# Two stage starts of a two-layer transformer kernel: load order and buffers of the middle stage, and the experts' plan moved into routing

**Profile.** How to read it: one execution, slowest core, us unless ns; L and a number is a source line. 1 busy time by engine, 2 the same in 40 slices (tenths; PEclk the granted TensorE clock), 3 DMA queues, 4 the chain that set the end, 5 groups by cost and what they waited for, 6 DMA issues and landing times. The chain is left out here.

```text
span 3516.0 us, 59702 instructions
## 1 busy us (share of the span) xinstructions
PE 3217.7 (92%) x17236; PEld 1883.3 (54%) x17237; DVE 2323.5 (66%) x5671; ACT 1628.9 (46%) x2471; POOL 1465.6 (42%) x1848
## 2 busy tenths in 40 slices
PE   7999997998977999998799699999999874999998
PEld 3666664675653444444566333333333363788887
DVE  4656563676866888886466499999999577222222
ACT  2323322553543666666244267767767531233332
POOL 1545444445764444443366511111111066455554
PEclk8999998999997999999799799999999997999999
DMA  2000000002446434341356643333333263444442
GB/s 92 25 22 22 15 16 12 9 12 82 150 161 125 127 113 125 113 126 48 121 202 207 171 137 111 104 110 112 109 115 99 67 208 120 168 147 137 141 146 75
DMA packets 275180, 369.23 MB, mean 105 GB/s; under 512 B 46722, under 2 KB 232178, under 8 KB 275058
## 3 DMA queue, kind: packets, MB, share of 16 engines
q1 hardware_dynamic: 253042, 314.17, 27.7%
q0 software_dynamic: 18176, 50.49, 5.3%
q10 hardware_dynamic: 3840, 3.15, 0.7%
HBM read 249.17 MB, written 128.18 MB: 107 GB/s over the span
## 5 line engine op out<-in xcount | busy, mean ns | idle before, releaser
L1317 DVE TENSOR_REDUCE full_mx<-full_psS 128x1 f32<-128x512 f32 x1024 | 659.7, 687 | 76.0 <-PE full_psS L1170 73.3
L1259 ACT ACTIVATE full_pT<-full_psT 128x1024 f32<-128x1024 f32 x512 | 496.3, 1021 | 215.6 <-PE full_psT L1191 209.7
L1259 ACT ACTIVATE causal_pT<-causal_psT 128x1024 f32<-128x1024 f32 (+3 forms) x512 | 338.7, 710 | 216.3 <-PE causal_psT L1191 215.9
L1170 PE MATMUL full_psS<-full_ks,full_qs 96*128 96x512 bf16 x1024 | 356.5, 390 | 20.9 <-DMA full_ks<-parts_dram 19.0
L1384 POOL TENSOR_SCALAR_AFFINE_SELECT causal_pT<-causal_pT 128x256 f32<-128x256 f32 x512 | 205.0, 406 | 348.7 <-ACT causal_pT L1259 343.0
L1366 POOL DMA_DIRECT2D residual_dram<-x_res x64 | 36.2, 566 | 653.1 <-DMA full_qs<-full_mrow 653.1
L1191 PE MATMUL full_psT<-full_qs,full_ks 98*128 98x512 bf16 x1024 | 306.1, 380 | 0.3
L1317 DVE TENSOR_REDUCE causal_mx<-causal_psS 128x1 f32<-128x384 f32 (+1 forms) x512 | 301.1, 618 | 5.9 <-PE causal_psS L1174 3.3
L1170 PE MATMUL causal_psS<-causal_ks,causal_qs 96*128 96x128 bf16 (+3 forms) x1024 | 273.5, 310 | 22.4 <-DMA causal_ks<-parts_dram 19.4
L1170 PEld LDWEIGHTS full_psS<-full_ks,full_qs 96*128 96x128 bf16 x1024 | 98.7, 97 | 335.1 <-DVE full_mx L1317 221.9
L1202 PE MATMUL full_psO<-full_pT,full_vp 128*32 128x512 f32 x2048 | 272.8, 604 | 0.9 <-ACT full_pT L1259 0.6
(11 more groups left out here) (271 smaller groups left out, 5922.6 us busy)
## 6 DMA issues: line engine op xcount, KB each, us to landing
exp_w<-in_moe_W SPq DMA_DIRECT2D x35, 1024.0 KB, 7.1
parts_dram<-rot_parts SPq DMA_DIRECT2D x16, 1536.0 KB, 6.0
causal_qs<-parts_dram SPq DMA_DIRECT2D x384, 64.0 KB, 2.2
parts_dram<-mid_parts SPq DMA_DIRECT2D x16, 1536.0 KB, 6.0
full_qs<-parts_dram SPq DMA_DIRECT2D x384, 64.0 KB, 2.3
causal_ks<-parts_dram SPq DMA_DIRECT2D x360, 64.0 KB, 2.2
full_ks<-parts_dram SPq DMA_DIRECT2D x360, 64.0 KB, 2.7
exp_rt<-rows_dram SPq DMA_DIRECT2D x35, 260.0 KB, 3.0
```

Source lines behind the costliest of these rows:

```text
L1170: last = nc.tensor.matmul(psS[:, m, 0:seen(qt)], qs[p1][0:KS, h, qt * P:(qt + 1) * P], ks[p1][0:KS, h, 0:seen(qt)], start=True, stop=not b ...
L1259: nc.scalar.activation(pT[:, u % 2, 2 * pr:2 * pr + 2, first_q(u):T], psT[:, pr, :, first_q(u):T], ACT.Exp, scale=HD ** -0.5).then_inc(exp ...
L1317: nc.vector.reduce_max(out, scores, axis=AX.X).then_inc(max_done, 1)
```

**Old kernel.**

| what | before |
|---|---|
| median of three runs | 3517.14 us (3515.21 to 3518.5) |
| profiled execution, its own time | 3517.9 us |
| its span in the profile | 3516.0 us |
| TensorE matmul busy | 3217.7 us, 92% |
| VectorE busy | 2323.5 us, 66% |
| ScalarE / GpSimd busy | 1628.9 / 1465.6 us |
| mean granted TensorE clock | 0.957 |
| routing: last VectorE instruction (L2028) / start of the last scatter's issue (L1928) | 2966.39 / 2970.55 us |
| experts: plan complete (L2179) | 2988.17 us |
| experts: the five clearings issued (L2119) | 2983.47 to 2987.83 us |
| middle stage: TensorE's transposes of att start, b = 3 and the last | 1725.57 / 1932.0 us |

**Computes.**

```python
x = x + ga * attn_out @ w_out                       # middle stage: out projection, gated residual
h = layernorm(x) * (1 + cb) + sb                    # middle stage
q, k, v = h @ Wq + bq, h @ Wk + bk, h @ Wv + bv     # middle stage
...                                                 # full attention of q, k, v
x1 = layernorm(h + attn @ Wo + bo)                  # routing
e = remainder(floor(x1 @ router_w + router_b), 4)   # routing
y = relu(x1 @ W1[e] + b1[e]) @ W2[e] + b2[e]        # experts
out = x + gb * layernorm(x1 + y)
```

**Change tried.** In the middle stage gate and attention tile get two buffers each, with a semaphore for each buffer. The first attention tile is loaded first, then the gate, `w_out`, the second tile, and the other weights after that; TensorE waits for `w_out` alone ahead of the first projection and for the other weights ahead of the first round. The third attention transpose now stands ahead of the first transpose of h. In routing, plan and clearing of rows are put at the end of the stage; the stage gets two more small loads and a memset. The expert stage begins with the loads of the first pair's rows and weights, then come its constants, then the other pairs.

```diff
@@ output_and_qkv_phase
-        gate = sb("gate", [P, C])
-        att = sb("att", [P, J, C])
+        gate = [sb(f"gate{i}", [P, C]) for i in range(2)]
+        att = [sb(f"att{i}", [P, J, C]) for i in range(2)]
...
-            for ap, name in ((wo, "w_out"), (wq, "Wq"), (wk, "Wk"), (wv, "Wv")):
-                sp.dma_start(ap[:], d[name].rearrange("(k p) n -> p k n", p=P)).then_inc(weights, 16)
-            sp.dma_start(bv[:], d["rows"][ROWS.index("bv")].partition_broadcast(P)).then_inc(weights, 16)
-
-            def load(b):
-                if not (isinstance(b, int) and b == 0):
-                    sp.wait_ge(yg_done, b)
-                sp.dma_start(gate[:], k.mrows_dram[2, b].partition_broadcast(P)).then_inc(gate_loaded, 16)
-                sp.dma_start(att[:], k.att_dram[b]).then_inc(att_loaded, 16)
+            def load(b, p):
+                if not (isinstance(b, int) and b < 2):
+                    sp.wait_ge(yg_done, b - 1)
+                sp.dma_start(att[p][:], k.att_dram[b]).then_inc(att_loaded[p], 16)
+                sp.dma_start(gate[p][:], k.mrows_dram[2, b].partition_broadcast(P)).then_inc(gate_loaded[p], 16)
...
-            load(0)
+            load(0, 0)
+            load_weights(wo, "w_out").then_inc(w_out_loaded, 16)
+            load(1, 1)
             load_modulation(0, 0)
+            for ap, name in ((wv, "Wv"), (wq, "Wq"), (wk, "Wk")):
+                load_weights(ap, name).then_inc(weights, 16)
+            sp.dma_start(bv[:], d["rows"][ROWS.index("bv")].partition_broadcast(P)).then_inc(bv_loaded, 16)
+            load(2, 0)
             load_modulation(1, 1)
-            load(1)
-            load(2)
+            load(3, 1)
             load_modulation(2, 0)
             store_source(0, 0)
-            load(3)
...
-            pe.wait_ge(weights, 80)
-            transpose_attention(0)
+            transpose_attention(0, 0, 0)
+            pe.wait_ge(w_out_loaded, 16)
             project_out(0)
-            transpose_attention(1)
+            transpose_attention(1, 0, 1)
             project_out(1)
-            transpose_h(0)
-            transpose_attention(2)
+            transpose_attention(2, 1, 0)
+            transpose_h(0, 3)
             project_out(2)
+            pe.wait_ge(weights, 48)
             round_(0)
@@ route_phase
+            sp.dma_start(number[:], d["number"][:, 0:NT]).then_inc(plan_loaded, 16)
+            sp.dma_start(pad_ids[:], d["pad_ids"]).then_inc(plan_loaded, 16)
...
             load_source(B - 1, 1)
+
+            def clear_rows(first):
+                sp.dma_start(k.rows_dram[first, :].rearrange("(s q) c -> q s c", q=P),
+                             pad[:].unsqueeze(1).to_broadcast([P, 2, ROW])).then_inc(padded, 16)
+
+            sp.wait_ge(pads_ready, 1)
+            for e in range(NE):
+                clear_rows(bass.ds(sp.value_load(free[0:1, e:e + 1], min_val=0, max_val=k.ROWS_ALL - PAIR), PAIR))
+            clear_rows(slice(NE * k.CAP, NE * k.CAP + PAIR))
+            sp.wait_ge(plan_done, 1)
+            sp.wait_ge(padded, 16 * PADS)
...
+            nc.gpsimd.memset(pad[:], 0.0).then_inc(init, 1)
+            pool.wait_ge(init, 2)
...
             round_(rounds - 1, rest=2)
 
+            planned = [0]
...
+            dve.wait_ge(plan_loaded, 32)
+            nc.vector.tensor_copy(pad[:, ROW_ID:ROW_ID + 1].bitcast(I32), pad_ids[:])
+            nc.vector.tensor_copy(free[:], k.next_row[0:1, :]).then_inc(pads_ready, 1)
...
+            nc.vector.tensor_scalar(k.row_of[:], plan_r[:], float(NE * k.CAP), None, ALU.min).then_inc(plan_done, 1)
+            dve.wait_ge(plan_done, 1)
@@ expert_phase
-            sp.wait_ge(pads_ready, 1)
-            for e in range(NE):
-                clear_rows(bass.ds(sp.value_load(free[0:1, e:e + 1], min_val=0, max_val=k.ROWS_ALL - PAIR), PAIR))
-            clear_rows(slice(NE * k.CAP, NE * k.CAP + PAIR))
-            sp.wait_ge(plan_done, 1)
-            sp.wait_ge(padded, 16 * PADS)
-            for p in range(RING):
+            load(0, 0, 0)
+            sp.dma_start(b1[:], d["moe_b1_cols"].rearrange("p (e f) -> p e f", e=NE)).then_inc(loaded, 16)
+            sp.dma_start(b2[:], d["moe_b2_rows"].partition_broadcast(P)).then_inc(loaded, 16)
+            for n, ap in rowb.items():
+                sp.dma_start(ap[:], d["rows"][ROWS.index(n)].partition_broadcast(P)).then_inc(loaded, 16)
+            for p in range(1, RING):
                 load(p, 0, p)
```

More of the change, by code:

```diff
@@ L1438, in output_and_qkv_phase @@
         psQ = ps("psQ", [P, 2, T])
-        weights, gate_loaded, att_loaded = sem("weights"), sem("gate_loaded"), sem("att_loaded")
+        w_out_loaded, weights, bv_loaded = sem("w_out_loaded"), sem("weights"), sem("bv_loaded")
+        gate_loaded = [sem(f"gate_loaded{i}") for i in range(2)]
+        att_loaded = [sem(f"att_loaded{i}") for i in range(2)]
         aT_ps, aT_done, y_done, yg_done, x_done = sem("aT_ps"), sem("aT_done"), sem("y_done"), sem("yg_done"), sem("x_done")
@@ L1454, in _, with load_weights @@
         def _(sp):
-            for ap, name in ((wo, "w_out"), (wq, "Wq"), (wk, "Wk"), (wv, "Wv")):
-                sp.dma_start(ap[:], d[name].rearrange("(k p) n -> p k n", p=P)).then_inc(weights, 16)
-            sp.dma_start(bv[:], d["rows"][ROWS.index("bv")].partition_broadcast(P)).then_inc(weights, 16)
-            def load(b):
-                if not (isinstance(b, int) and b == 0):
-                    sp.wait_ge(yg_done, b)
-                sp.dma_start(gate[:], k.mrows_dram[2, b].partition_broadcast(P)).then_inc(gate_loaded, 16)
-                sp.dma_start(att[:], k.att_dram[b]).then_inc(att_loaded, 16)
+            def load(b, p):
[3 more added lines that the diff above has]
+                sp.dma_start(gate[p][:], k.mrows_dram[2, b].partition_broadcast(P)).then_inc(gate_loaded[p], 16)
+            def load_weights(ap, name):
+                return sp.dma_start(ap[:], d[name].rearrange("(k p) n -> p k n", p=P))
             def load_modulation(b, p):
@@ L1493, in _ @@
                     store_source(2 * i + p + 1, 1 - p)
-                    load(2 * i + p + 4)
+                    load(2 * i + p + 4, p)
                     load_modulation(2 * i + p + 3, 1 - p)
@@ L1511, in _, with transpose_attention @@
         def _(pe):
-            def transpose_attention(b):
-                pe.wait_ge(att_loaded, 16 * b + 16)
+            def transpose_attention(b, i, p):
+                pe.wait_ge(att_loaded[p], 16 * i + 16)
                 if not (isinstance(b, int) and b == 0):
                     pe.wait_ge(aT_done, b)
-                if not (isinstance(b, int) and b < 2):
+                if not (isinstance(b, int) and b < 3):
                     pe.wait_ge(hT_done, b - 1)
-                to_channels(nc, k, psA, att).then_inc(aT_ps, 1)
+                to_channels(nc, k, psA, att[p]).then_inc(aT_ps, 1)
             def project_out(b):
@@ L1528, in project_out, with transpose_h @@
                 last.then_inc(y_done, 1)
-            def transpose_h(b):
+            def transpose_h(b, copied=None):
                 pe.wait_ge(z_done, b + 1)
-                pe.wait_ge(aT_done, max(min(b + 2, B), 2) if isinstance(b, int) else b + 2)
+                pe.wait_ge(aT_done, copied or (min(b + 2, B) if isinstance(b, int) else b + 2))
                 to_channels(nc, k, psA, z).then_inc(zT_done, 1)
@@ L1562, in round_ @@
                     if left > 3:
-                        transpose_attention(b + 3)
+                        transpose_attention(b + 3, i + 1 + p, 1 - p)
                     project_qk(b, p, [1])
@@ L1624, in _ @@
             copy_attention(1)
+            copy_attention(2)
             modulate(0, 0)
-            copy_attention(2)
             round_(0)
@@ L1634, in _, with residual @@
         def _(dve):
-            def residual(b):
+            def residual(b, i, p):
                 dve.wait_ge(y_done, b + 1)
-                dve.wait_ge(gate_loaded, 16 * b + 16)
+                dve.wait_ge(gate_loaded[p], 16 * i + 16)
                 if not (isinstance(b, int) and b == 0):
                     dve.wait_ge(x_done, b)
-                nc.vector.tensor_tensor(y[:], psY[:], over_tiles(gate[:]), ALU.mult).then_inc(yg_done, 1)
+                nc.vector.tensor_tensor(y[:], psY[:], over_tiles(gate[p][:]), ALU.mult).then_inc(yg_done, 1)
                 dve.wait_ge(yg_done, b + 1)
@@ L1676, in round_ @@
                     if left > 3:
-                        residual(b + 3)
+                        residual(b + 3, i + 1 + p, 1 - p)
                     split(b, p, [2, 3])
-            dve.wait_ge(weights, 80)
-            residual(0)
+            residual(0, 0, 0)
             normalize(0)
-            residual(1)
+            residual(1, 0, 1)
             normalize(1)
-            residual(2)
+            residual(2, 1, 0)
+            dve.wait_ge(bv_loaded, 16)
             round_(0)
@@ L1772, in route_phase @@
```

(116 more changed lines are left out.)

**Outcome.** Faster: a run takes 0.74% less time than it did.

The changed kernel takes 3492.4 us (median of 4 runs, 3487.63 to 3492.78) against 3517.6 us before: ratio 0.9926, interval 0.9909 to 0.9943, or 25 us. The span of the profiled execution falls from 3516.0 to 3490.7 us.

A forecast was written before the change was run, and what follows sets the result against it. The prediction took TensorE's waits at the starts of the serial middle and expert stages to set the end. Savings of 16.5 + 1.5 + 6.4 = 24.4 us gave 3493 us, range 3485 to 3503.

The forecast's parts named there:

- third term: Middle stage's start: about 1.5 us more saved because the idle stretches that precede slow matmuls vanish.
- First term: Middle stage's start: the first attention tile, loaded first, brings TensorE's start forward by about 4.3 us.
- Second term: Middle stage, second and third transposes: with two buffers the waits of 6.46 and 5.89 us both go.
- 10.7 us by the missing plan: Experts' start: without plan and clearing, rows can be issued after about 1 us, saving about 10.7 us.
- 2.5 us for the constants: Experts' start: constants queued behind 1 MB of weights hold ScalarE's first copy by an estimated 2.5 us.
- 1 us for routing's longer end: Routing's end: the plan beside the last scatters costs perhaps 1 us.
- 0.8 us for its start: Routing's start: two more small loads cost 0.8 us.
- The way it could have ended slower: Middle stage: TensorE at its lower clock for two batches, each about 34 us, not 17; about 3527 us; slower 0.02.

**Why the prediction was right, and where its terms were off.**

The prediction said 24.4 us less, 3493 us; measured were 3492.4 us against 3517.6, 25 us less. The direction held, and so did the waits that it named. Several terms were off and one loss was left out, and they cancelled, so that the total came out so close is in part luck. Of the middle stage 18.0 us were predicted (16.5 + 1.5; its three waits alone add up to 16.7), and in the traces it is 20.7 us shorter; of routing and experts 6.4 us were predicted and 6.4 to 6.5 came. That makes 27.2 us in the traces, and the profiled kernel after had started causal attention, ahead of all that was changed, 1.8 us later by chance.

**Main cause.** In the kernel before, TensorE waited at the start of the middle stage three times for an attention tile: until 9.05 us after the stage's first load, because five weight and bias loads and a gate were issued first, then 6.46 and 5.89 us, because the tile's only buffer was free only after the batch before. With the changed middle stage alone the whole kernel took 3496.45 us against 3516.18, so 19.7 of the 25 us are the middle stage's. Two buffers alone gave 13.9 us and the load order alone 9.8 us. Behind these waits TensorE also ran slowly, and that came back with them (third term).

**First term: the first tile 4.3 us earlier.** It was 5.56 us (from 9.05 to 3.49 us after the stage's first load). The 4.7 us that the prediction took for a load had been read from a later load that is issued behind its gate. With the load order alone, one buffer and each tile ahead of its gate, that same later load took 3.50 us, and the two later waits shrank by 1.67 and 2.08 us. So the step that failed was to take a duration from a load with another load before it.

**Second term: the waits of 6.46 and 5.89 us go.** They went whole: with two buffers neither transpose waits for a load. The first two terms together are 17.9 us, where 16.5 were predicted.

**Third term: 1.5 us by faster matmuls behind the waits.** This was the largest miss, and the 1.5 us were not worked out from any measured row. In the window of 49.24 us before the first V projection the same 80 matmuls took 24.50 us at a granted clock of 0.61 before and 17.57 us at 0.78 after: 6.9 us. The kernel before with its waits filled by matmuls that nobody reads, no load moved, ran this stretch at 0.95 and was 9.6 us shorter in it. Granted clocks of 0.61 and 0.95 are means of two levels, 1.2 and 2.4 GHz; an output projection behind such a wait took 5.27 to 6.41 us, and 3.72 us where the wait was filled. The Trainium skill, "TensorE: Matmul & The Clock Gate", section "What's actually happening", says that the gate between 1.2 and 2.4 GHz follows how busy the array has been recently; the trace agrees, with 6.41 against 3.72 us for the same sixteen matmuls. The three terms together, 5.56 + 12.35 + 6.9 = 24.8 us, are the 24.7 us by which the first V projection comes earlier.

**Missing term: 4 us given back in the first round.** The prediction said that nothing is gained behind the start, and put no loss there. From the first V projection to the second it is 17.09 us before and 21.02 us after; with the new load order alone and with two buffers alone it is 16.34 us each. Of the 3.9 us, 2.05 are slower matmuls (TensorE is busy 15.75 us at a granted clock of 1.00 before, 17.80 us at 0.92 after) and 1.9 are idle time (1.34 and 3.22 us). The trace of the changed kernel shows the chain there:

```profile
1690.33 2.35 POOL L1712 TENSOR_TENSOR mid_src<-mid_z,mid_smod 128x1024 f32<-128x1024 f32 x1 [1.50 <-DVE mid_z L93]
...
1691.42 2.35 DVE L1649 TENSOR_TENSOR x_res<-x_res,mid_y 128x1024 f32<-128x1024 f32 x1
...
1692.76 3.22 POOL L1716 TENSOR_TENSOR mid_src<-mid_src,mid_smod 128x1024 f32<-128x1024 f32 x1
...
1699.93 2.36 DVE L1649 TENSOR_TENSOR x_res<-x_res,mid_y 128x1024 f32<-128x1024 f32 x1
...
1701.66 0.69 ACT L1613 ACTIVATE mid_parts<-mid_psQ,cols_sb 128x512 bf16<-128x512 f32 x1 [0.27 <-PE mid_psQ L1555]
...
1705.17 0.74 DVE L1670 SCALAR_TENSOR_TENSOR mid_rest<-mid_psQ,cols_sb,mid_parts 128x512 f32<-128x512 f32 x1
...
1705.95 0.63 ACT L1616 ACTIVATE mid_parts<-mid_rest 128x512 bf16<-128x512 f32 x1 [3.60 <-DVE mid_rest L1670]
...
1706.48 1.01 ACT L1595 ACTIVATE mid_aT<-mid_psA 128x1024 f32<-128x1024 f32 x1
...
1707.54 5.41 PE L1531 MATMUL mid_psY<-mid_wo,mid_aT 128*128 128x256 f32 x16 [3.22 <-ACT mid_aT L1595]
```

VectorE's residual and norm of three batches now follow each other so closely that VectorE runs late: its first remainder of Q (L1670) starts at 1705.17, though ScalarE finished its input at 1702.35. With load order alone and with two buffers alone VectorE waits there for ScalarE, 1.31 and 1.03 us. ScalarE waits 3.60 us for it and copies the next attention tile only then, and TensorE idles 3.22 us for that copy; the projection behind it takes 5.41 us, not 3.62. Two additions to x (L1649) that run beside GpSimd's products take 2.35 and 2.36 us, where the first of them took 1.22 us; with load order alone both take 1.22 us, with two buffers alone 2.35 and 1.51. The Trainium skill, "SBUF — State Buffer", section "SBUF: two separate sides", says that a VectorE operation with two inputs in SBUF and a GpSimd operation that reads SBUF exclude each other for a whole instruction; the trace agrees: GpSimd's product ends at 1690.33 + 2.35 = 1692.68, the addition at 1691.42 + 2.35 = 1693.77, 1.1 us later as if it had begun only then, and GpSimd's next sum takes 3.22 us, where it took 2.34 us in the kernel before. The runs show that load order alone and buffers alone don't lose these 4 us. The changed stage joins the two and also transposes the third attention tile ahead of the first h, and no run separates the joining from that move; that VectorE's lateness loses them is read from three traces, and no run that makes VectorE faster there has tried it; how much of the lateness is the two long additions and how much the work itself stays open.

**Experts: 10.7 us by the missing plan, less 2.5 us for the constants, 1 us for routing's longer end and 0.8 us for its start.** The load of the first rows now stands at the stage's start, 11.0 us earlier in it: 11.70 us before, and now the 0.7 us that reading the row's number takes (2990.37 to 2991.07 in the kernel before). Routing's end grew by 0.8 us: from routing's last slot numbers on VectorE to the experts' first load it was 13.2 us before and 14.7 us after, and 0.7 us of that is the reading of the row's number. The constants cost twice the estimated 2.5 us: from the issue of rows to the first hidden matmul it was 6.64 us before and 11.50 us after, so 4.9 us, and 7.14 us with the constants loaded in routing. They are 768 KB behind 1 MB of weights, and the 2.5 us were not worked out from any measured row. Routing's start, with two more small loads, was expected 0.8 us longer and was 0.9 us shorter (8.16 us from first load to first transpose against 9.06). Kernels without the two loads had 7.9 to 9.1 us there, so this is spread, not an effect of them. 11.0 + 0.9 - 4.9 - 0.8 make 6.2 us, and the traces show 6.4 to 6.5 us. With the changes in routing and experts alone the time fell by 7.2 us (ratio 0.998, 0.9971 to 0.999). The agreement with the predicted 6.4 us is luck: the constants cost 2.4 us more, and the spread at routing's start gave 1.7 us back.

**The way it could have ended slower** was a clock that stays low in the middle stage. It rose instead, from a mean of 0.61 to 0.78 in the stage's start, and fell only from 1.00 to 0.92 in the first round. The 1.8 us by which causal attention started later are spread: over eight kernels that don't differ up to there it started between 1063.2 and 1066.2 us.

**What to carry to other kernels.**

At a stage's start, issue what the first instruction of the busiest engine needs ahead of all weights that come later, and give a second buffer to a tile whose load waits for its last reader. Price a wait on TensorE at more than its length: the matmuls behind it are slow too, here 6.9 us on top of 17.9 us of waits. Then look at which engine is next: the denser the start, the sooner another engine (here VectorE) or another load (here constants behind 1 MB of weights) takes part of it back.

**What the runs showed of the hardware that was not expected.**

- Matmuls of no use made the kernel before faster: 20 calls of 128 x 512 in three waits took it from 3518.49 to 3507.24 us, with the granted clock of the stretch at 0.95 in place of 0.61.
- A gate of 128 KB issued ahead of a tile of 512 KB delayed TensorE's transpose of that tile by 1.67 and 2.08 us, against the tile issued first. From the tile's own issue to the transpose it was 4.74 and 5.11 us behind the gate, and 3.50 and 3.40 us ahead of it.
- Four loads issued right behind 1 MB of weights landed so late that their reader started at 2971.73, 7.7 us after the last of them began to be issued. The Trainium skill, "DMA: Bandwidth & Descriptors", section "Queues, rings and completion order", says that an engine of the DMA takes the descriptors of one ring in order; the trace agrees: the copy, which waits for the last of the four loads, started 10.8 us after the load of its rows was issued with the constants behind the weights (2960.92 to 2971.73), and 4.0 us with them loaded in routing (2962.00 to 2966.04).
